# A graph layer pair: the second group of x transposed by TensorE too

## The chip, the cores and the metric

One Trainium2 chip, of which the kernel uses one core. The metric is the device time of one execution in microseconds (us), the median of several runs. Engines are named as the profile names them: PE is TensorE (PEld its weight loads), DVE is VectorE, ACT is ScalarE, POOL is GpSimd, SP is SyncE, which issues nearly all DMAs.

## The reference

`x` is 4096 by 256 (float32), `adj` is a symmetric 4096 by 4096 matrix of zeros and ones with ones on the diagonal. Two layers follow each other, each with a residual and a layer norm:

```python
# layer 0
node_att = softmax(x @ node_w, axis=0)
h = x @ edge_w
e = where(adj > 0, h @ h.T, -9e15)
out0 = adj * (node_att * softmax(e, axis=1)) @ (x @ weight) + bias
x = layernorm(x + out0)
# layer 1
A = adj + eye;  d = sum(A, axis=0) ** -0.5
out1 = tanh(((d[:, None] * A * d[None, :]) @ x) @ W.T + b)
x = layernorm(x + out1)
```

## The kernel before

Every float32 operand of a matmul is split into a high and a low float16 part; a product is then three matmuls (high by high, high by low, low by high). ACT writes the high part, DVE subtracts it from the whole and writes the low part.

**Start-up (0 to about 64 us).** x is worked on in 8 groups of 512 rows. For each group g, a projection (`project_h(g)`, 12 matmuls of 128x512) gives h transposed, and `project_support(g)` (two halves, each 12 matmuls of 128x257) gives the support and the node logits. Both need x transposed. Group 0 is transposed by TensorE in `project_first` (8 float32 transposes into the PSUM bank pair `E[1]`, L436), and ACT (`high_x0`, L809) and DVE (`low_x0`, L1037) split it out of PSUM. Groups 1 to 7 take another way: ACT and DVE split the rows in place (`high_x` L723, `low_x` L990) and SP sends both parts through two DMA transposes (`transpose_group`, L263 and L266). TensorE's order is written out by hand: `project_first`, `project_support(0)`, `project_h(1)`, `project_support(1)`, `project_h(2)`, `project_support(2)`, `project_h(3)`, `project_support(3)`, `project_h(4)` to `project_h(7)`, the scores of row block 0, the supports 4 to 7. SP's order is: loads of x group 0, of the edge weights, of w0, of node_w (256 separate elements), of x groups 1 and 2, the transposes of group 1, the loads 3 and 4, the transposes of group 2, and so on to group 7, then the loads of the first block of adj. A support half waits for the PSUM pair that the half two before it used (`sup_split`), a projection for the group two before it (`h_split`).

**First layer (about 64 to 723 us).** 32 row blocks of 128 rows, each cut in 4 pieces of 1024 columns. Per block: `scores` (48 matmuls, L479) into three PSUM pairs `E[0..2]`, so that piece 3 reuses `E[0]` and waits for the mask of piece 0 (`e_masked`); DVE adds the mask and takes the maximum (`mask_and_max`, L1068); ACT takes the exponentials (L773) and the high part (`high_part`, L783), DVE the low part (`low_part`, L1080); SP transposes each piece by DMA (`transpose_piece`); `product` (128 matmuls, L492 and L494) follows one block later. Meanwhile ACT turns the next block of adj into negatives and bytes (`negate`, `to_bytes`), DVE checks it (`check`), and after each second block SP stores the packed bytes to DRAM (`store_pair`, 1 MB). Blocks 2 and up run in loops, the first and last are written out.

**Change of layers (about 700 to 726 us).** SP issues, in order: the transposing load of packed row 0, `store_pair` of the last pair, the four pieces of the last block, two half loads of packed row 1, a wait for that store, and the loads of rows 2 and 3.

**Second layer (to the end).** `aggregate` (128x512 matmuls on the packed bytes, L537; L595 and L621 for the last blocks), `linear` (6 matmuls, L529), tanh on ACT, and on DVE the residual and the layer norm of each row block (`tail`). In `aggregate_last` TensorE waits after tile 25 for DVE's low part (`low_pair`, L1371) and then issues `linear(NB - 4, 4)`.

Of the kernel before, what the change touches and what calls it, by code (L numbers as in the profile page):

```python
# [5 lines left out]
P = 128  # L6
ALU = mybir.AluOpType
ACT = mybir.ActivationFunctionType
# [34 lines left out]
def split_path(nc, block, bad, flag, adj8, x, adj, w0, b0, node_w, edge_w, w1, b1, out):  # L43
# [17 lines left out]
    with ExitStack() as ctx:  # L61
# [6 lines left out]
        def sem(name):  # L68
            return ctx.enter_context(nc.semaphore("s_" + name))
# [101 lines left out]
        w_loaded = sem("w_loaded")  # L171
        eye_ready = sem("eye_ready")
        x0_turned = sem("x0_turned")
        x0_high = sem("x0_high")
# [82 lines left out]
        def _(sp):  # L257
            def load_group(g):
                sp.dma_start(x1[:, g * GR:(g + 1) * GR, :], x_groups[g]).then_inc(x_loaded[g], 16)

            def transpose_group(g):
                sp.wait_ge(x_high, g)
                sp.dma_start_transpose(xT[g][:, 0, :, :, :].rearrange("p r k n -> p (r k) n"), xs[(g - 1) % NX][:, 0, :]  # L263
                                       ).then_inc(xt_loaded[g], 16)
                sp.wait_ge(x_split, g)
                sp.dma_start_transpose(xT[g][:, 1, :, :, :].rearrange("p r k n -> p (r k) n"), xs[(g - 1) % NX][:, 1, :]  # L266
                                       ).then_inc(xt_loaded[g], 16)
# [94 lines left out]
            load_transposed(0, pair_rows(0))  # L362
            store_pair(NB - 1, pair_rows(NB // 2 - 1))
            for w in range(W):
                transpose_piece(NB - 1, 1, w)
            load_transposed_half(1, 0, at_half)
            load_transposed_half(1, 1, at_loaded[1])
            sp.wait_ge(u_stored, 16 * (NB // 2))
            for w in range(W):
                sp.wait_ge(pt_loaded[w], 16 * NB)  # L370
            for k in range(AB // 2, AB):
                load_transposed(k, pair_rows(k))

            def store_row(j, b, dest):
# [24 lines left out]
        def _(pe):  # L399
            terms = [(k, s, m) for k in range(KD) for s, m in ((0, 0), (0, 1), (1, 0))]  # L400

            def project_h(g):

                pe.wait_ge(xt_loaded[g], 32)
# [47 lines left out]

            project_first()
            pe.wait_ge(w_split, 2)
            project_support(0)
# [159 lines left out]
            def aggregate_last():  # L615

                pe.wait_ge(at_loaded[3], 8 * (NQ - 2) + 16)
                for k in range(KD):
                    for jj in range(NB):
                        for s in range(2):  # L620
                            last = nc.tensor.matmul(  # L621
                                HB[0][k][:, 0:2 * P], G[:, jj, s * D + k * P:s * D + (k + 1) * P],
                                AT8[:, 3, jj * 2 * P:(jj + 1) * 2 * P],
                                start=(jj == 0 and s == 0), stop=(jj == NB - 1 and s == 1))
                        if k == 0 and jj == 25:
                            pe.wait_ge(hb_split, 2 * NQ)
                            linear(NB - 4, 4)
                        if k == 1 and jj == 20:
                            pe.wait_ge(lin_biased, NB - 2)
                            pe.wait_ge(hb_split, 2 * NQ + 1)  # L630
                            last_linears(0, ((0, 0), (0, 1), (1, 2)))
                    last.then_inc(ag_done, 1)
                    if k == 0:
                        linear(NB - 3, 5)
                    else:
                        pe.wait_ge(hb_high, 2 * NQ + 2)
                        last_linears(1, ((0, 0), (0, 1)))
                        pe.wait_ge(hb_split, 2 * NQ + 2)
                        last_linears(1, ((1, 2),))
# [9 lines left out]
        def _(pool):  # L649
# [37 lines left out]
            pool.wait_ge(b_loaded[1], 16)  # L687
            pool.wait_ge(x_split, NG - 1)
            add_bias(0)
# [28 lines left out]
        def _(act):  # L718
            def high_x(g):
                act.wait_ge(x_loaded[g], 16)  # L720
                if g > NX:
                    act.wait_ge(xt_loaded[g - NX], 32)
                nc.scalar.activation(xs[(g - 1) % NX][:, 0, :], x1[:, g * GR:(g + 1) * GR, :].rearrange("p r d -> p (r d)"),  # L723
                                     ACT.Copy, scale=X_SCALE).then_inc(x_high, 1)
# [34 lines left out]

            def convert_half(n, b, h, first=False):  # L760

                act.wait_ge(a_loaded[h], 16 * (n + 1))
                for w in range(HW * h, HW * (h + 1)):
                    negate(n, w, first)
                to_bytes(n, b, h, first)
# [50 lines left out]
            act.wait_ge(w_loaded, 32)  # L816
# [19 lines left out]
            high_h(7)  # L836
            for g in range(3, 7):
                act.wait_ge(xt_loaded[g], 32)
# [6 lines left out]
            to_bytes(0, 0, 0, first=True)  # L845
            act.wait_ge(w_loaded, 48)
            nc.scalar.activation(w1_halves[0], w1_sb, ACT.Copy, scale=W1_SCALE).then_inc(w1_split, 1)
# [28 lines left out]
            stage(2, 0)  # L876
            weights(1, 1)
            with act.Fori(2, NB - 3, 2) as n0:
# [64 lines left out]
        def _(dve):  # L943
# [44 lines left out]
            def low_x(g):  # L988
                dve.wait_ge(x_high, g)
                nc.vector.scalar_tensor_tensor(  # L990
                    out=xs[(g - 1) % NX][:, 1, :], in0=x1[:, g * GR:(g + 1) * GR, :].rearrange("p r d -> p (r d)"),
                    scalar=X_SCALE, in1=xs[(g - 1) % NX][:, 0, :], op0=ALU.mult, op1=ALU.subtract).then_inc(x_split, 1)

# [46 lines left out]

            make_eye()
            low_x0(0)
            low_w(0, edge16, edge_sb, EDGE_SCALE)
            low_x0(1)
            low_w(1, w0n16, w0n, W0_SCALE)
            low_x(1)
            low_x(2)
# [183 lines left out]
            def step(n, b, before=2, last=False):  # L1231
# [5 lines left out]
                mask_and_max(n, b, 0, first=(n == 1) if first else False)  # L1237
                if before:
                    residual_2(n - 2, b)
                mask_and_max(n, b, 1, first=(n == 1) if first else False)  # L1240
# [5 lines left out]
                mask_and_max(n, b, 2, first=(n == 1) if first else False)  # L1246
                if before:
# [4 lines left out]
                row_scale_3(n - 1)  # L1252
                mask_and_max(n, b, 3, first=(n == 1) if first else False)
                row_max(n, b)
# [23 lines left out]

            step(2, 0, before=1)
            step(3, 1, before=1)  # L1280
# [834 lines left out]
```

## Time and profile before

| what | value |
|---|---|
| median of 3 runs | 975.31 us (975.07 to 976.87) |
| profiled execution | 977.78 us, of which its span 976.0 us |
| PE busy | 955.5 us (98% of the span) |
| DVE busy | 745.0 us (76%) |
| ACT busy | 612.3 us (63%) |
| DMA queue q1 | 181.17 MB, 76.4% of 16 engines |
| chain that ended last | PE 93%, DVE 3%, DMA 2%, ACT 1%, issue 1% |

The profile is of one execution. A row of its timeline gives start and length in us, engine, source line, operation, and in brackets how long the engine had been idle and what ended that. Lengths of matmuls include a pipelined end, so the distance of their starts is what counts.

### The profile page before, as it was taken

What the parts mean: (1) busy time and instruction counts of PE and PEld (TensorE: products, weight loads), DVE (VectorE), ACT (ScalarE), POOL (GpSimd) and SP (SyncE); (2) the same over time, 40 slices, a digit from 0 to 9 for tenths busy, and PEclk for the clock granted to TensorE, in tenths of its full rate; (3) what the DMA queues carried; (4) which work ended last, traced back from release to release, by engine and by line L of the source; (5) the groups of instructions that cost most, each with busy time, mean ns of one, the idle gap of its engine ahead of it and who ended that gap; (6) DMA issues with size and microseconds to landing.
All of it is one profiled execution on the core that took longest, in us unless ns stands there. A gap on an engine that the chain in (4) does not pass through costs nothing.

```text
span 976.0 us, 17099 instructions
## 1 busy us (share of the span) xinstructions
PE 955.5 (98%) x5272; PEld 513.7 (53%) x5272; DVE 745.0 (76%) x1896; ACT 612.3 (63%) x763; POOL 183.8 (19%) x495
## 2 busy tenths in 40 slices
PE   6999999999999999999999999999999999999996
PEld 4564555555555555555555555555554544444575
DVE  5789889898898988889898898988882444455376
ACT  4688887888887887887887888888851000000010
POOL 2020233131331313223132331314120000000000
PEclk9999999999999999999999999999999999999999
DMA  8969999998988989889998899989892344423401
GB/s 207 246 154 250 241 230 241 207 240 220 253 222 204 243 204 258 239 193 243 207 244 228 222 238 207 243 219 254 163 204 53 72 103 103 89 52 86 103 23 36
DMA packets 369956, 181.61 MB, mean 186 GB/s; under 512 B 350464, under 2 KB 359680, under 8 KB 359680
## 3 DMA queue, kind: packets, MB, share of 16 engines
q1 hardware_dynamic: 369920, 181.17, 76.4%
q8 instruction: 18, 0.29, 0.1%
q14 instruction: 18, 0.15, 0.1%
HBM read 72.35 MB, written 20.97 MB: 96 GB/s over the span
## 4 chain that ended last, share of the span: by engine, by line
PE 93%; DVE 3%; DMA 2%; ACT 1%; issue 1%; SPq 0%; DVEq 0%
PE s_E L479 34%; PE s_O L492 22%; PE s_E L537 19%; PE s_O L494 11%; PE s_E L409 2%; PE s_E L529 2%; PE s_E L621 1%; DMA s_x<-in_x_dram 1%; PE s_O L426 1%; DMA s_PT<-s_X 1%; PE s_E L426 1%; DVE s_nt L1140 0%; ACT s_M L773 0%; PE s_E L547 0%; DMA s_M<-s_PT 0%
## 5 line engine op out<-in xcount | busy, mean ns | idle before, releaser
L479 PE MATMUL s_E<-s_hT,s_hI 128*128 128x512 f16 x1536 | 336.9, 379 | 1.2 <-DVE s_piecemax L1068 1.2
L492 PE MATMUL s_O<-s_sup,s_PT 128*128 128x512 f16 x1024 | 334.6, 379 | 2.0 <-DMA s_PT<-s_X 2.0
L494 PE MATMUL s_O<-s_sup,s_PT 128*128 128x256 f16 x1024 | 279.1, 273 | 0.0
L479 PEld LDWEIGHTS s_E<-s_hT,s_hI 128*128 128x128 f16 x1536 | 150.1, 98 | 179.4 <-DVE s_piecemax L1068 1.7
L537 PE MATMUL s_E<-s_M,s_hT 128*128 128x512 fp8e4 x880 | 194.0, 379 | 0.0
L773 ACT ACTIVATE s_M<-s_M,s_negmax 128x1024 f32<-128x1024 f32 x128 | 145.5, 1137 | 47.8 <-DVE s_negmax L1075 47.8
L492 PEld LDWEIGHTS s_O<-s_sup,s_PT 128*128 128x128 f16 x1024 | 100.2, 98 | 123.2 <-issue 2.3
L1068 DVE CUSTOM_DVE_ANT_0 s_M<-s_E,s_negs 128x1024 f32<-128x1024 f32 x128 | 156.4, 1222 | 0.3 <-issue 0.3
L984 DVE SCALAR_TENSOR_TENSOR s_junk<-s_A 128x1024 f16<-128x1024 f32 x128 | 156.4, 1222 | 0.0
L783 ACT ACTIVATE s_M<-s_M 128x1024 f16<-128x1024 f32 x96 | 101.5, 1057 | 62.5 <-DVE s_M L1080 55.2
L537 PEld LDWEIGHTS s_E<-s_M,s_hT 128*128 128x128 f16 x880 | 86.1, 98 | 98.5
L749 ACT ACTIVATE s_negs<-s_A 128x1024 bf16<-128x1024 f32 x128 | 127.3, 1041 | 0.5 <-DMA s_A<-in_adj_dram 0.5
L1080 DVE SCALAR_TENSOR_TENSOR s_M<-s_M 128x1024 f16<-128x1024 f32 x96 | 122.9, 1280 | 5.1 <-ACT s_M L783 0.2
L757 ACT ACTIVATE s_U<-s_A 128x2048 uint8<-128x2048 f32 x64 | 121.4, 1897 | 0.0
L910 ACT ACTIVATE s_A<-s_A 128x256 f32<-128x256 f32 x32 | 13.3, 417 | 156.8 <-DVE s_A L1326 156.8
L494 PEld LDWEIGHTS s_O<-s_sup,s_PT 128*128 128x128 f16 x1024 | 100.2, 98 | 14.9
L671 POOL TENSOR_TENSOR s_nt<-s_ny 128x1 f32<-128x1 f32 x96 | 19.2, 200 | 457.1 <-DVE s_ny L1124 452.0
L1080 DVE SCALAR_TENSOR_TENSOR s_X<-s_M,s_X 128x1024 f16<-128x1024 f32 x32 | 39.2, 1225 | 60.9 <-ACT s_X L783 60.9
L1326 DVE SCALAR_TENSOR_TENSOR s_A<-s_E,s_dunscaled,s_b_sb 128x256 f32<-128x256 f32 x32 | 15.4, 483 | 88.3 <-PE s_E L529 87.9
L675 POOL TENSOR_TENSOR s_nt<-s_nt,s_consts 128x1 f32<-128x1 f32 x96 | 48.3, 504 | 7.7 <-POOL s_nt L673 0.2
L660 POOL TENSOR_TENSOR s_x<-s_x,s_b_sb 128x256 f32 (+1 forms) x32 | 38.0, 1193 | 32.6 <-DMA s_b_sb<-in_L_gnn_b_dram 32.6
L1093 DVE TENSOR_TENSOR s_colsum<-s_colsum,s_U 128x4096 uint16<-128x4096 uint16 x16 | 36.7, 2293 | 1.4
(145 smaller groups left out, 712.1 us busy)
## 6 DMA issues: line engine op xcount, KB each, us to landing
s_A<-in_adj_dram SPq DMA_DIRECT2D x64, 1024.0 KB, 5.2
adj<-s_U SPq DMA_DIRECT2D x16, 1024.0 KB, 5.1
s_x<-in_x_dram SPq DMA_DIRECT2D x8, 512.0 KB, 5.0
out_dram<-s_A SPq DMA_DIRECT2D x32, 128.0 KB, 1.7
s_PT<-s_M SPq DMA_TRANSPOSE x96, 4.5
s_PT<-s_X SPq DMA_TRANSPOSE x32, 4.5
s_M<-adj SPq DMA_TRANSPOSE x17, 7.0
s_PT<-in_L_gnn_edge_w_dram SPq DMA_DIRECT2D x1, 256.0 KB, 4.1
```

The source lines that it names most:

```text
L479: last = nc.tensor.matmul(E[w % NE][:, half * CH:(half + 1) * CH], hI[:, b, s, k, :], hT[:, m, k, col:col + CH], start=(n == 0), stop=(n = ...
L492: nc.tensor.matmul(O[b][:, :], PT[:, w, t * P:(t + 1) * P], sup[:, j, :], start=(j == 0), stop=False)
L494: last = nc.tensor.matmul(O[b][:, 0:D], PT[:, w, PC + t * P:PC + (t + 1) * P], sup[:, j, 0:D], start=False, stop=(j == NB - 1))
L537: last = nc.tensor.matmul(HB[b][k], G[:, jj, s * D + k * P:s * D + (k + 1) * P], AT8[:, 2 * b:2 * b + 2, jj * 2 * P:(jj + 1) * 2 * P], sta ...
L675: nc.gpsimd.tensor_tensor(t, t, consts15[:, 0:1], ALU.add).then_inc(newton, 1)
L749: nc.scalar.activation(negs[:, w, :], A[:, w // HW, (w % HW) * PC:(w % HW + 1) * PC], ACT.Copy, bias=NEG_BIG, scale=-NEG_BIG).then_inc(neg ...
L757: nc.scalar.activation(U_lanes[:, h * HALF:(h + 1) * HALF, b], A[:, h, :], ACT.Copy, scale=BYTE_ONE).then_inc(u_ready, 1)
L773: nc.scalar.activation(M[:, b, w * PC:(w + 1) * PC], M[:, b, w * PC:(w + 1) * PC], ACT.Exp, bias=negmax[:, b:b + 1], scale=1.0, accum_out= ...
L783: nc.scalar.activation(HL[b][w][:, 0:PC], M[:, b, w * PC:(w + 1) * PC], ACT.Copy, scale=P_SCALE).then_inc(p_high, 1)
L984: nc.vector.scalar_tensor_tensor(out=junk[:, w % 2, :], in0=a, scalar=1.0, in1=a, op0=ALU.is_equal, op1=ALU.not_equal, accum_out=unequal[: ...
L1068: nc.vector.tensor_tensor_reduce(out=M[:, b, w * PC:(w + 1) * PC], in0=E[w % NE], in1=negs[:, w, :], scale=1.0, scalar=-3.0e38, op0=ALU.ad ...
L1080: nc.vector.scalar_tensor_tensor(out=HL[b][w][:, PC:2 * PC], in0=M[:, b, w * PC:(w + 1) * PC], scalar=P_SCALE, in1=HL[b][w][:, 0:PC], op0= ...
```

## The change

- `transpose_group(1)` is gone from SP. TensorE gets `turn_second`: 8 transposes of x group 1 into `E[1]`, between `project_first` and `project_support(0)`. ACT and DVE split them out of PSUM into `xT[1]` (one instruction each, in the places of `high_x(1)` and `low_x(1)`), and `project_h(1)` waits for that.
- node_w is loaded from ACT's queue at its start, not by SP between w0 and x group 1. SP waits for x group 0 before it issues the load of group 2; the loads 3 and 4 follow at once.
- ACT makes the high part of the edge weights ahead of that of x group 0, DVE their low part likewise.
- Block 2: ACT's `negate(2, 0)` stands ahead of `high_part(1, 1, 3)`, DVE's `mask_and_max(2, 0, 0)` between `low_part(1, 1, 2)` and `low_part(1, 1, 3)` instead of behind all of `check(2, ...)`. Blocks 2 and 3 are written out on ACT.
- At the change of layers `store_pair(NB - 1)` stands behind the four pieces and the two half loads, and the wait for it behind the loads of rows 2 and 3.
- In `aggregate_last` the wait and `linear(NB - 4, 4)` stand after tile 29 instead of 25.

```diff
             load_group(0)
             sp.dma_start(edge_sb, edge_w.rearrange("(k p) d -> p k d", p=P)).then_inc(edge_loaded, 16)
             sp.dma_start(w0n[:, :, 0:D], w0.rearrange("(k p) d -> p k d", p=P)).then_inc(w_loaded, 16)
-            sp.dma_start(w0n[:, :, D:D + 1], node_w.rearrange("(k p) d -> p k d", p=P),
-                         allow_slow_non_contiguous=True).then_inc(w_loaded, 16)
             load_group(1)
+            sp.wait_ge(x_loaded[0], 16)
+            sp.sem_inc(sp_passed, 1)
             load_group(2)
-            transpose_group(1)
             load_group(3)
             load_group(4)
             transpose_group(2)
...
             load_transposed(0, pair_rows(0))
-            store_pair(NB - 1, pair_rows(NB // 2 - 1))
             for w in range(W):
                 transpose_piece(NB - 1, 1, w)
             load_transposed_half(1, 0, at_half)
             load_transposed_half(1, 1, at_loaded[1])
-            sp.wait_ge(u_stored, 16 * (NB // 2))
+            store_pair(NB - 1, pair_rows(NB // 2 - 1))
...
+            def turn_second():
+                pe.wait_ge(x_loaded[1], 16)
+                for r in range(GR):
+                    for k in range(KD):
+                        last = nc.tensor.transpose(E[1][:, (r * KD + k) * P:(r * KD + k + 1) * P],
+                                                   x1[:, GR + r, k * P:(k + 1) * P], turn_eye)
+                last.then_inc(x0_turned, 1)
...
             project_first()
+            turn_second()
             pe.wait_ge(w_split, 2)
             project_support(0)
...
-                        if k == 0 and jj == 25:
+                        if k == 0 and jj == 29:
                             pe.wait_ge(hb_split, 2 * NQ)
                             linear(NB - 4, 4)
...
-            high_x0(0)
+            act.dma_start(w0n[:, :, D:D + 1], node_w.rearrange("(k p) d -> p k d", p=P),
+                          allow_slow_non_contiguous=True).then_inc(node_loaded, 16)
             act.wait_ge(edge_loaded, 16)
             nc.scalar.activation(edge16[:, 0, :, :], edge_sb, ACT.Copy, scale=EDGE_SCALE).then_inc(w_high, 1)
+            high_x0(0)
             high_x0(1)
...
-            high_x(1)
+            act.wait_ge(x0_turned, 3)
+            nc.scalar.activation(xT[1][:, 0, :, :, :].rearrange("p r k n -> p (r k n)"), E[1], ACT.Copy, scale=X_SCALE
+                                 ).then_inc(x0_high, 1)
...
-            weights(1, 1)
+            act.wait_ge(negmax_ready, 2)
+            exps(1, 1, 0)
+            for w in range(1, W):
+                exps(1, 1, w)
+                high_part(1, 1, w - 1)
+            act.wait_ge(a_loaded[0], 16 * 3)
+            negate(2, 0)
+            high_part(1, 1, W - 1)
...
-            low_x(1)
+            dve.wait_ge(x0_high, 3)
+            nc.vector.scalar_tensor_tensor(
+                out=xT[1][:, 1, :, :, :].rearrange("p r k n -> p (r k n)"), in0=E[1], scalar=X_SCALE,
+                in1=xT[1][:, 0, :, :, :].rearrange("p r k n -> p (r k n)"), op0=ALU.mult, op1=ALU.subtract
+                ).then_inc(x0_split, 1)
...
-            for w in range(W):
-                low_part(1, 1, w)
-                check(2, w)
+            low_part(1, 1, 0)
+            check(2, 0)
+            low_part(1, 1, 1)
+            check(2, 1)
+            low_part(1, 1, 2)
+            mask_and_max(2, 0, 0)
+            low_part(1, 1, 3)
+            check(2, 2)
+            check(2, 3)
```

## Rows read from the trace of the kernel before

**Rows 1.** Waits of TensorE in the whole span: total, times, longest (us)
```profile
PE s_E L409 <- DMA s_M<-s_PT: 2.6, 1, 2.6
PE s_O L492 <- DMA s_PT<-s_X: 2.0, 1, 2.0
PE s_E L479 <- DVE s_piecemax L1068: 1.2, 1, 1.2
PE s_E L529 <- DVE s_A L1371: 0.3, 1, 0.3
```

**Rows 2.** Timeline of TensorE, start-up: start, length, operation, idle before
```profile
4.41 1.94 PE L436 MATMUL s_E<-s_y,s_x 128*128 128x128 f32 x8 [4.41 <-DMA s_x<-in_x_dram]
6.71 3.73 PE L449 MATMUL s_E<-s_M,s_X 128*128 128x512 f16 x12 [0.35 <-ACT s_X L814]
...
10.27 1.49 PE L426 MATMUL s_O<-s_PT,s_M 128*128 128x257 f16 x12
...
22.56 2.75 PE L409 MATMUL s_E<-s_M,s_X 128*128 128x512 f16 x12
```

**Rows 3.** The chain of waits between 3 and 21 us: start, length, what
```profile
12.48 3.21 DMA s_M<-s_PT
15.74 4.32 PE s_E L409 x12
```

**Rows 4.** Forms of two lines: count, duration min/median/max in ns, first and last start
```profile
L436 PE MATMUL s_E<-s_y,s_x x8: 421/421/448, 4.4 to 5.9; 128*128 128x128 f32 x8
...
L409 PE MATMUL s_E<-s_M,s_X x84: 376/379/634, 15.7 to 43.2; 128*128 128x512 f16 x84
```

**Rows 5.** Two stretches: length, busy by engine (instructions), PEclk, DMA share, GB/s
```profile
8.70:10.20 1.50, 1.50 (x8) 0.68 (x7) 0.69 (x1) 0.72 (x2) 0.00 (x0) 1.00 0.16 56
...
17.00:18.00 1.00, 1.00 (x4) 0.45 (x3) 0.00 (x0) 0.00 (x0) 0.00 (x0) 0.50 1.04 332
```

**Rows 6.** Timeline of ACT and DVE, start-up
```profile
8.59 0.63 ACT L817 ACTIVATE s_PT<-s_PT 128x514 f16<-128x514 f32 x1 [1.45 <-DMA s_PT<-in_L_gnn_node_w_dram]
...
10.00 1.06 ACT L723 ACTIVATE s_PT<-s_x 128x1024 f16<-128x1024 f32 x1 [0.78 <-DMA s_x<-in_x_dram]
...
12.34 1.01 ACT L728 ACTIVATE s_hT<-s_E 128x1024 f16<-128x1024 f32 x1
...
13.61 1.22 DVE L996 SCALAR_TENSOR_TENSOR s_hT<-s_E,s_hT 128x1024 f16<-128x1024 f32 x1
...
14.75 0.69 DVE L1005 SCALAR_TENSOR_TENSOR s_sup<-s_O,s_sup 128x512 f16<-128x512 f32 x1
```

**Rows 7.** Timeline of SP's queue: low parts of group 2 and of group 7
```profile
16.65 2.94 SPq L266 DMA_TRANSPOSE s_M<-s_PT  x1
...
37.51 1.34 SPq L266 DMA_TRANSPOSE s_M<-s_PT  x1
```

**Rows 8.** Timeline of blocks 2 and 3: mask of piece 0, TensorE's piece 3
```profile
93.39 1.22 DVE L1068 CUSTOM_DVE_ANT_0 s_M<-s_E,s_negs 128x1024 f32<-128x1024 f32 x1
94.67 2.76 PE L479 MATMUL s_E<-s_hT,s_hI 128*128 128x512 f16 x12 [1.19 <-DVE s_piecemax L1068]
...
113.16 1.22 DVE L1068 CUSTOM_DVE_ANT_0 s_M<-s_E,s_negs 128x1024 f32<-128x1024 f32 x1
```

**Rows 9.** Timeline at the change of layers, SP and TensorE
```profile
704.47 0.50 SPq L286 DMA_DIRECT2D adj<-s_U  x1
...
711.84 0.38 PE L492 MATMUL s_O<-s_sup,s_PT 128*128 128x512 f16 x1 [1.96 <-DMA s_PT<-s_X]
```

**Rows 10.** The chain of waits there, one row
```profile
705.85 5.85 DMA s_PT<-s_X
```

**Rows 11.** DMA issues of the page: count, median us to landing
```profile
s_PT<-s_X SPq DMA_TRANSPOSE x32, 4.5
```

**Rows 12.** Timeline of the last aggregation: TensorE's wait, DVE's last early tail
```profile
955.54 0.83 PE L529 MATMUL s_E<-s_w,s_A 128*128 128x256 f16 x6 [0.33 <-DVE s_A L1371]
...
965.20 0.41 DVE L1149 TENSOR_SCALAR s_A<-s_y,s_meanvar,s_ny 128x256 f32<-128x256 f32 x1
```

More of the change, by code:

```diff
@@ L172, in split_path @@
         eye_ready = sem("eye_ready")
+        node_loaded = sem("node_loaded")
         x0_turned = sem("x0_turned")
@@ L261, in transpose_group @@
             def transpose_group(g):
-                sp.wait_ge(x_high, g)
-                sp.dma_start_transpose(xT[g][:, 0, :, :, :].rearrange("p r k n -> p (r k) n"), xs[(g - 1) % NX][:, 0, :]
+                sp.wait_ge(x_high, g - 1)
+                sp.dma_start_transpose(xT[g][:, 0, :, :, :].rearrange("p r k n -> p (r k) n"), xs[g - 2][:, 0, :]
                                        ).then_inc(xt_loaded[g], 16)
-                sp.wait_ge(x_split, g)
-                sp.dma_start_transpose(xT[g][:, 1, :, :, :].rearrange("p r k n -> p (r k) n"), xs[(g - 1) % NX][:, 1, :]
+                sp.wait_ge(x_split, g - 1)
+                sp.dma_start_transpose(xT[g][:, 1, :, :, :].rearrange("p r k n -> p (r k) n"), xs[g - 2][:, 1, :]
                                        ).then_inc(xt_loaded[g], 16)
@@ L372, in _ @@
                 load_transposed(k, pair_rows(k))
+            sp.wait_ge(u_stored, 16 * (NB // 2))
             def store_row(j, b, dest):
@@ L400, in _ @@
             terms = [(k, s, m) for k in range(KD) for s, m in ((0, 0), (0, 1), (1, 0))]
+            def turn_second():
[5 more added lines that the diff above has]
+                last.then_inc(x0_turned, 1)
             def project_h(g):
-                pe.wait_ge(xt_loaded[g], 32)
+                if g == 1:
+                    pe.wait_ge(x0_split, 3)
+                else:
+                    pe.wait_ge(xt_loaded[g], 32)
                 if g >= 2:
@@ L687, in _ @@
             pool.wait_ge(b_loaded[1], 16)
-            pool.wait_ge(x_split, NG - 1)
+            pool.wait_ge(x_split, NG - 2)
             add_bias(0)
@@ L758, in to_bytes, with convert_half @@
                                      ).then_inc(u_ready, 1)
-            def convert_half(n, b, h, first=False):
+            def convert_half(n, b, h, first=False, ahead=0):
                 act.wait_ge(a_loaded[h], 16 * (n + 1))
-                for w in range(HW * h, HW * (h + 1)):
+                for w in range(HW * h + ahead, HW * (h + 1)):
                     negate(n, w, first)
@@ L836, in _ @@
             high_h(7)
-            for g in range(3, 7):
+            for g in range(4, 8):
                 act.wait_ge(xt_loaded[g], 32)
@@ L845, in _ @@
             to_bytes(0, 0, 0, first=True)
-            act.wait_ge(w_loaded, 48)
+            act.wait_ge(w_loaded, 32)
             nc.scalar.activation(w1_halves[0], w1_sb, ACT.Copy, scale=W1_SCALE).then_inc(w1_split, 1)
@@ L876, in _ @@
             stage(2, 0)
-            weights(1, 1)
-            with act.Fori(2, NB - 3, 2) as n0:
+            act.wait_ge(negmax_ready, 2)
[6 more added lines that the diff above has]
+            high_part(1, 1, W - 1)
+            convert_half(2, 0, 0, ahead=1)
+            convert_half(2, 0, 1)
+            stage(3, 1)
+            weights(2, 0)
+            normalise(0, 0)
+            convert(3, 1)
+            stage(4, 0)
+            weights(3, 1)
+            normalise(1, 1)
+            with act.Fori(4, NB - 3, 2) as n0:
                 for b in range(2):
@@ L988, in low_x @@
             def low_x(g):
-                dve.wait_ge(x_high, g)
+                dve.wait_ge(x_high, g - 1)
                 nc.vector.scalar_tensor_tensor(
-                    out=xs[(g - 1) % NX][:, 1, :], in0=x1[:, g * GR:(g + 1) * GR, :].rearrange("p r d -> p (r d)"),
-                    scalar=X_SCALE, in1=xs[(g - 1) % NX][:, 0, :], op0=ALU.mult, op1=ALU.subtract).then_inc(x_split, 1)
+                    out=xs[g - 2][:, 1, :], in0=x1[:, g * GR:(g + 1) * GR, :].rearrange("p r d -> p (r d)"),
+                    scalar=X_SCALE, in1=xs[g - 2][:, 0, :], op0=ALU.mult, op1=ALU.subtract).then_inc(x_split, 1)
             def low_h(g):
@@ L1226, in _, with step @@
             add_columns(1)
-            for w in range(W):
-                low_part(1, 1, w)
-                check(2, w)
-            def step(n, b, before=2, last=False):
+            low_part(1, 1, 0)
[7 more added lines that the diff above has]
+            check(2, 3)
+            def step(n, b, before=2, last=False, masked=False):
                 o = 1 - b
@@ L1236, in step @@
                     residual_1(n - 2, b)
-                mask_and_max(n, b, 0, first=(n == 1) if first else False)
+                if not masked:
+                    mask_and_max(n, b, 0)
                 if before:
                     residual_2(n - 2, b)
-                mask_and_max(n, b, 1, first=(n == 1) if first else False)
+                mask_and_max(n, b, 1)
                 if before:
@@ L1245, in step @@
                     moments_2(n - 2, b, first)
-                mask_and_max(n, b, 2, first=(n == 1) if first else False)
+                mask_and_max(n, b, 2)
                 if before:
@@ L1252, in step @@
                 row_scale_3(n - 1)
-                mask_and_max(n, b, 3, first=(n == 1) if first else False)
+                mask_and_max(n, b, 3)
                 row_max(n, b)
@@ L1277, in degree_step @@
                                                  HM_SCALE / (G_SCALE * BYTE_VALUE * W1_SCALE), None, ALU.mult))
-            step(2, 0, before=1)
+            step(2, 0, before=1, masked=True)
             step(3, 1, before=1)
```

9 lines of the change are left out of this document (4 added, 5 removed).

## The prediction, made before the changed kernel ran

> **What bounds the kernel now.** The page says TensorE is busy for 98% of the span, so I read its waits first [rows 1]: whatever is not in that list can only matter by making TensorE wait. The list has four entries that this change touches: 2.6 us before the second projection, 2.0 us before the product of the last row block, 1.2 us in the scores of block 2, 0.3 us in the last aggregation. Between 94.7 and 709.9 us TensorE waits for nothing, so what it wins at the start arrives at the change of layers unless a new wait appears.
>
> Next I read the timeline of the start-up. TensorE transposes group 0 from 4.41 us, projects it from 6.71, does the first support from 10.27 in two halves of 1.33 us each, and is through at 12.94 (its last end, which the pipeline draws out, is 13.1) [rows 2]. Then it waits for the DMA transposes of group 1, whose low part is issued at 12.48 and lands 3.21 us later, and the projection that starts at 15.74 takes 4.32 us [rows 3], while the same 12 matmuls take 2.75 with the pipelined end, some 2.6 net, at 22.56 [rows 2]. The reason stands in the stretch 17 to 18 us: a granted clock of 0.50 of full speed, so 1.2 GHz instead of 2.4 [rows 5]; the longest of these matmuls is 634 ns against a median of 379 [rows 4]. So the missing transposes cost twice: 2.65 us of idling and 4.32 - 2.59 = 1.73 us of slow clock after it.
>
> **The change part by part.**
>
> *Start-up.* Removed: 2.65 + 1.73 = 4.38 us. ACT now makes the high edge weights before the first piece of x; TensorE waited for them by 0.35 us [rows 2], and as the first copy of x is now second, I take 0.15 back (bounds 0 and 0.35). Together 4.5.
>
> Added on TensorE: 8 float32 transposes. The 8 of group 0 start 213 ns apart (1.5 us from first to last) and last 421 ns each [rows 4]. They ran just after an idle start, and 421 - 213 = 208 is what a slow 128x512 matmul has beyond its own 427 ns of columns (634 - 427 = 207), while a fast one has 379 - 216 = 163. So they were at the slow clock, and at the fast one I expect 107 to 120 ns each: 0.95 us for 8 (bounds 0.85 and 1.7, the slow rate). Is x group 1 there by 10.1 us? ACT got it at 9.98 [rows 6], but in 8.7 to 10.2 us the DMA engines moved only 56 GB/s [rows 5]: the bytes were nearly all over, and a few engines were late. I blame the 256 single elements of node_w, issued ahead of it in the same queue, for which ACT waited until 8.59 [rows 6]. They go to another queue, and group 2 is held back until group 0 has landed. So x group 1 comes earlier than 9.98, and `turn_second` doesn't wait: it runs from 10.1 to 11.05, the first support to 13.7.
>
> Added on ACT and DVE: nothing, the copies replace others. From the end of the transposes, ACT needs 1.01 us and DVE 1.22 [rows 6]; with semaphore times that is 11.2 to 12.25 and 12.25 to 13.5. `project_h(1)` can start at 13.7, just uncovered. If the cover fails by some tenths, that is the price, one for one. Behind it DVE has `low_x(2)` (1.2), `low_h(0)` (1.2) and the first half of the support (0.7 and the logits): 13.5 + 1.2 + 1.2 + 0.8 = 16.7, while TensorE is ready for the first half of support 1, which needs that PSUM pair, at 13.7 + 2.6 = 16.3. What is late next is DVE, by 0.35 us. Balance: 4.5 - 0.95 - 0.35 = 3.2 to 3.3; `project_h(2)` starts at 19.4 instead of 22.6.
>
> It needs the transposes of group 2 by then. Before, the low part was issued at 16.65 and held SP for 2.94 us [rows 7], behind the loads of groups 3 and 4. These now go out at about 5 us, and the transposes are issued at 13.4 and 14.8. With 3.2 us to land [rows 3] they are there at 18.0, 1.4 us in time. The later groups are paced by TensorE itself, through `high_h` and `low_x`; the last low part goes at 37.5 [rows 7] and is 3.5 us before its use, so it needs to shift with the rest, and SP has two transposes less to issue. I let the 3.3 us pass in full (bounds 1.0, where group 2 or 7 is late, and 4.2).
>
> A rule of the Trainium skill speaks against the added transposes ("TensorE: Matmul & The Clock Gate", Part 4): a transpose does not count as activity of the array in the way a matmul does, so a burst of them could let the clock fall. The trace of before disagrees so far: after the 8 transposes of group 0 the matmuls ran slow for 2.0 us (6.71 to 8.7), after the bare wait at 15.74 for 3.3 us, so the transposes had helped. By the rule, the clock would be low in support 0 and the second projection; that is the third rival below.
>
> *Block 2.* TensorE waited 1.19 us for the mask of piece 0, which DVE did from 93.39 to 94.6 [rows 8]. The mask now stands before one `low_part` and two `check`, each over 1.15 us, so it ends at about 90.8 and the wait goes. What is late next: DVE's total work to the end of block 2 is the same, so block 3 comes no earlier on DVE while TensorE is 1.19 us earlier. There the mask starts at 113.16 and ends at 114.4 [rows 8]; TensorE wants it 7.8 us after its block start (three pieces), at 115.6 before, 114.4 now. That is a margin of nothing, and I book 1.1 us (bounds 0.5 and 1.2).
>
> *Change of layers.* The last block's piece 0 was issued at 705.85, took 5.85 us [rows 10] and let TensorE wait 1.96 us; the 1 MB store stood ahead of it since 704.47 [rows 9]. The same transfer takes 4.5 us in the median [rows 11]. 5.85 - 4.5 = 1.35 is the gain at least if nothing else is slow; without the store there is less than usual in the queue, but the 1 MB load of packed row 0 is still there. I take 1.6 (bounds 0.5 and 1.96). The pieces 1 to 3 are paced by DVE's `low_part`, not by this. The half loads are issued earlier than before, the loads of rows 2 and 3 behind the store have some 25 us until `aggregate(1)`; I cost them at nothing.
>
> *Last aggregation.* Four tiles are 4 x 2 x 0.11 = 0.9 us; DVE was 0.33 us late [rows 12], so the wait goes: 0.33. Behind it, DVE's two tails must end before its low part of the last pair. They ended at 965.6 [rows 12], 0.8 us before that; the later `linear` shifts them by at most 0.15. Nothing is lost (bounds 0 and 0.33).
>
> Sum: 3.3 + 1.1 + 1.6 + 0.3 = 6.3 us. Against the profiled execution (977.78, span 976.0 and 1.8 around it) that is 971.5; the median of the runs is 2.5 lower, 975.31, and so I predict 969.0.
>
> **The rivals.**
>
> 1. *The DMA transposes take the place of the ones removed.* Group 2, or one of the later ones, lands later than TensorE wants it, and TensorE idles and gets the slow clock again. For it: the transposes of group 2 took SP 2.94 us [rows 7], and DMA is at a share of 1.04 at 17 us [rows 5]. Against it: the loads ahead of it are over by then. A wait of 1.0 us with the slow clock behind it (1.73) leaves 0.6 of the 3.3: 971.7.
>
> 2. *Slower: node_w comes late.* On ACT's queue it shares the DMA engines with 2.5 MB of x and weights. Support 0 needs it: from its landing L, ACT 0.63, DVE 0.7, both halves and the projection at a clock that has fallen: the second projection ends at L + 1.4 + 2.7 + 2.6 + 1.7 = L + 8.4, against 20.06 before. With the 3.0 us of the other parts, the kernel is slower than before from L = 14.7 on. At L = 17 it is 975.31 + 2.3 = 977.6. Against it: node_w is now issued first of all, and in the middle of the queue it landed at 8.59 [rows 6].
>
> 3. *The clock falls by the transposes.* Support 0 (2.7 us) and part of the projection at half rate. Priced by the stretch that was slow before, 1.7 us is lost once more: 970.7.
>
> 4. *The blocks of the first layer don't let it pass.* DVE or the adj loads were the true limit between 46 and 95 us, and the waits come back as TensorE arrives earlier. The start gain is halved and block 2 gives nothing: 975.31 - 1.6 - 1.9 = 971.8.
>
> **How the numbers follow.** Forecast 0.68, rival 1 0.11, rival 2 0.03, rival 3 0.06, rival 4 0.12. A measurement here can tell 0.2%, or 1.95 us, from no change. The forecast's own bounds are 4.5 to 7.5 us of gain, so 967.8 to 970.8; to take in rivals 1, 3 and 4 the range goes up to 972.2, and down to 967.5. Faster by over 0.2% (below 973.4): the forecast and rivals 1, 3 and 4 but for their worst ends, 0.94. Within 0.2%: 0.03. Slower: rival 2 at its price, 0.03.
>
> **What would show it.** The list of TensorE's waits after: no entry of a DMA before L409, none of L1068 or below 0.2 us, the one of L492 below 0.6 us, none of L1371. The granted clock is 1.00 from 13 to 20 us. 8 more transposes within 1 us from about 10.1 us; `project_h(1)` from 13.7 and `project_h(2)` from 19.4. If `project_h(2)` starts at 19.4 but the block scores after 90 us are not 4.4 us earlier, rival 4 is right. I am wrong in the main if a DMA of group 2 or 3 appears in the list, or node_w before ACT's high part of w0 later than 9 us.

## The result

| kernel | median, us | ratio to before, 95% interval |
|---|---|---|
| before | 975.83 (975.07 to 977.02, 7 runs) | |
| changed | 972.38 (971.95 to 973.62, 7 runs) | 0.9964 (0.9953 to 0.9976) |
| changed, once more on another occasion | 973.39 (972.46 to 973.85, 8 runs) | 0.9971 (0.9961 to 0.9982) |

The change makes the kernel 2.6 to 3.5 us faster. The prediction was 969.0 us, a gain of 6.3, with a range up to 972.2: right in sign, 1.8 to 2.4 times too large in size, and outside its own range, by 0.2 us in the first measurement and by 1.2 in the second.

The two profiled executions don't show the miss: their spans are 976.0 before and 970.1 after, a difference of 5.9 us. The waits of TensorE in the changed kernel:

```profile
PE s_E L448 <- DMA s_x<-in_x_dram: 5.6, 1, 5.6
PE s_O L505 <- DMA s_PT<-s_X: 0.6, 1, 0.6
PE s_E L622 <- ACT s_A L959: 0.5, 1, 0.5
PE s_E L542 <- DVE s_A L1363: 0.2, 1, 0.2
```

All four waits of [rows 1] that the change aimed at are gone or shorter. But the first row is new: before, TensorE waited 4.41 us for x group 0 [rows 2]; now 5.6.

The timeline of TensorE in the changed kernel, to be laid beside [rows 2]:

```profile
5.63 1.94 PE L448 MATMUL s_E<-s_y,s_x 128*128 128x128 f32 x8 [5.63 <-DMA s_x<-in_x_dram]
7.51 3.39 PE L461 MATMUL s_E<-s_M,s_X 128*128 128x512 f16 x12
10.73 1.04 PE L407 MATMUL s_E<-s_y,s_x 128*128 128x128 f32 x8
11.61 1.50 PE L438 MATMUL s_O<-s_PT,s_M 128*128 128x257 f16 x12
12.94 1.49 PE L438 MATMUL s_E<-s_PT,s_M 128*128 128x257 f16 x12
14.27 2.75 PE L421 MATMUL s_E<-s_M,s_X 128*128 128x512 f16 x12
...
19.77 2.75 PE L421 MATMUL s_E<-s_M,s_X 128*128 128x512 f16 x12
```

The 8 new transposes (L407) take 0.88 us from their start to the start of the support. The second projection starts without a wait for data and takes 2.75 us, not 4.32 [rows 3]. `project_h(2)` starts at 19.77, where 19.4 had been forecast.

### The profile page after: what moved, and what is told of

Same layout as the page of the kernel before. It is cut to its first block, busy times and chain, and to the rows that moved or that the text cites. A ratio compares the mean times of both kernels' runs of the same rounds, so it can differ in the third digit from the quotient of the medians.

```text
span 970.1 us, 17103 instructions
## 1 busy us (share of the span) xinstructions
PE 954.2 (98%) x5280; PEld 514.3 (53%) x5280; DVE 744.6 (77%) x1896; ACT 612.1 (63%) x763; POOL 183.1 (19%) x495
## 4 chain that ended last, share of the span: by engine, by line
PE 85%; DVE 3%; issue 1%; DMA 1%; ACT 1%; SPq 0%; DVEq 0%
PE s_E L492 30%; PE s_O L505 21%; PE s_E L550 19%; PE s_O L507 10%; PE s_E L542 2%; PE s_E L634 1%; PE s_E L608 1%; DVE s_junk L1016 1%; DMA s_PT<-s_X 0%; DMA s_PT<-s_M 0%; DVE s_M L1104 0%; PE s_E L560 0%; SPq L327 0%; ACT s_M L784 0%; DVE s_X L1116 0%
## 5 line engine op out<-in xcount | busy, mean ns | idle before, releaser
L492 PE MATMUL s_E<-s_hT,s_hI 128*128 128x512 f16 x1536 | 336.9, 379 | 0.1
L505 PE MATMUL s_O<-s_sup,s_PT 128*128 128x512 f16 x1024 | 334.6, 379 | 0.6 <-DMA s_PT<-s_X 0.6
L492 PEld LDWEIGHTS s_E<-s_hT,s_hI 128*128 128x128 f16 x1536 | 150.1, 98 | 178.2 <-DVE s_piecemax L1104 0.6
L505 PEld LDWEIGHTS s_O<-s_sup,s_PT 128*128 128x128 f16 x1024 | 100.2, 98 | 121.7 <-issue 1.0
L684 POOL TENSOR_TENSOR s_nt<-s_ny 128x1 f32<-128x1 f32 x96 | 19.4, 202 | 454.7 <-DVE s_ny L1160 449.7
L688 POOL TENSOR_TENSOR s_nt<-s_nt,s_consts 128x1 f32<-128x1 f32 x96 | 46.2, 482 | 7.7 <-POOL s_nt L686 0.2
```

What stands on the lines that cost most here:

```text
L492: last = nc.tensor.matmul(E[w % NE][:, half * CH:(half + 1) * CH], hI[:, b, s, k, :], hT[:, m, k, col:col + CH], start=(n == 0), stop=(n = ...
L505: nc.tensor.matmul(O[b][:, :], PT[:, w, t * P:(t + 1) * P], sup[:, j, :], start=(j == 0), stop=False)
L688: nc.gpsimd.tensor_tensor(t, t, consts15[:, 0:1], ALU.add).then_inc(newton, 1)
```

## The experiments

Twelve runs followed, each timed beside the kernel before; two of them repeat kernels already measured. In each, two things are read: the time, and where TensorE stands in the start-up.

**The kernel before, a second profile.** No edit.

> The kernel before, once more, for a second profiled execution. Theory A: its start-up varies from run to run (when the data lands, and how long TensorE's clock stays at half after its wait for the transposes), and the execution profiled first was 2 us on the long side. Then this profile has a span near 974.0, and the 2 us are missing between 0 and 23 us: the second projection starts before 15.7, or takes less than 4.3 us, or project_h(2) starts at 21 instead of 22.6; everything behind has the same distances. Rival theory B: the profiled execution is longer than the others as such. Then this span is 976 again, with 4.3 us for the second projection. Ratio to before 1.000 in both.

Measured: 975.91 us, ratio 1.0001 (0.9992 to 1.0010); span 973.3, where the first profile had 976.0. TensorE's start-up in this second profile of the kernel before:

```profile
10.34 1.49 PE L426 MATMUL s_O<-s_PT,s_M 128*128 128x257 f16 x12
...
14.00 2.76 PE L409 MATMUL s_E<-s_M,s_X 128*128 128x512 f16 x12 [0.84 <-DMA s_M<-s_PT]
...
20.16 2.76 PE L409 MATMUL s_E<-s_M,s_X 128*128 128x512 f16 x12 [0.73 <-DMA s_M<-s_PT]
...
26.30 2.76 PE L409 MATMUL s_E<-s_M,s_X 128*128 128x512 f16 x12 [0.72 <-DMA s_M<-s_negs]
```

The same kernel waits 0.84 us before the second projection, not 2.65, and the 12 matmuls run at full pace. In return it waits 0.7 us each before the third and the fourth, which in the first profile had no wait: there TensorE came so late that the DMA transposes had caught up. What differs is when x lands. ACT got group 1 at 8.31 here, at 10.00 in [rows 6] (the second row is group 2):

```profile
8.31 1.06 ACT L723 ACTIVATE s_PT<-s_x 128x1024 f16<-128x1024 f32 x1 [0.74 <-DMA s_x<-in_x_dram]
9.67 1.06 ACT L723 ACTIVATE s_PT<-s_x 128x1024 f16<-128x1024 f32 x1 [0.31 <-DMA s_x<-in_x_dram]
```

The wait before the last product, 1.96 us in [rows 9], is 0.6 here, though the store still stands ahead of the piece:

```profile
PE s_E L409 <- DMA s_M<-s_PT: 1.6, 2, 0.8
PE s_E L479 <- DVE s_piecemax L1068: 1.2, 1, 1.2
PE s_E L409 <- DMA s_M<-s_negs: 0.7, 1, 0.7
PE s_O L492 <- DMA s_PT<-s_X: 0.6, 1, 0.6
```

So the first profile showed two long waits that this one doesn't; the wait of 1.2 in block 2 is the same in both. How common such an execution is can only be told roughly: the first profile took 977.78 us, one of the 11 executions timed here 977.98, and none of the 72 that were timed beside the experiments more than 977.03. Why x lands late in some executions stays open. ACT's wait for node_w, where it has one, ends late together with the one for group 1 (at 8.59, 8.34, 7.78 and 7.62 us in four profiles, group 1 always 1.4 to 1.5 us behind), so node_w may hold group 1 up, or both may be held up by something else.

**The changed kernel, a second profile.** No edit.

> The changed kernel once more. Theory A: start-up within 0.5 us of the first profile (first transposes at 5.6 us, project_h(2) at 19.8), span 970 to 971, ratio 0.9964. Rival: x group 0 landed at 5.6 by chance and lands at 4.4 here; then all is 0.5 to 1.2 us earlier.

Measured: 973.39 us, ratio 0.9971; span 971.4. Group 0 is late again (5.48); the first projection took 3.94 us instead of 3.39, `project_h(2)` starts at 20.29, and a DMA transpose costs 0.5 us before the sixth projection. The first profile of the changed kernel was its fastest execution (971.95), that of the kernel before (977.78) slower than all its 7 timed ones. Their difference of 5.8 us was never that of the medians.

**The start-up part alone.** `block 2`, the store and the last `linear` as before.

> Only the start-up part of the change (TensorE transposes group 1, node_w on ACT's queue, order of the loads); block 2, the store and the last linear as before. By the two first profiles this part is worth 2.8 us (project_h(2) at 19.8 instead of 22.6), so about 973.0. Theory A, by which ordinary runs of before lose 2 us less in the start-up than the profiled one: only 0.5 to 1.2 us, about 975, ratio 0.999. Its trace has TensorE waits of 1.2 us before the scores of block 2, about 2.0 before the last product and 0.3 in the last aggregation.

Measured: 974.75 us, ratio 0.9986 (0.9977 to 0.9995), 1.2 us faster. First transposes at 5.55, `project_h(2)` at 20.06; the waits of 1.2 (L492), 0.6 (L505) and 0.4 us (L542) are there. The 3.3 us of the prediction's largest term are some 1.2 (0.5 to 2.2 by the interval).

**The other three parts alone.** Start-up as before.

> Only the other three parts (mask of block 2 earlier, store behind the pieces, linear after tile 29), start-up as before. By the two first profiles 1.1 + 1.4 + 0.3 = 2.8 us (a bit more at the very end), so about 973.0, ratio 0.997, under theory A and B alike. Rival: these parts pay only when the start-up is early; then 974.5 or more.

Measured: 973.66 us, ratio 0.9977 (0.9968 to 0.9986), 2.3 us faster with 0.9 us of uncertainty. The waits of L479 and L1371 are gone from the list. Start-up and rest together make 3.5 us; the whole change brought 2.6 beside the same runs of the kernel before and 3.5 in its first measurement. With an uncertainty of 0.9 us in each part, the two agree, but no more can be said from the medians.

**One edit: node_w loaded from ACT's queue.**

```diff
-            sp.dma_start(w0n[:, :, D:D + 1], node_w...).then_inc(w_loaded, 16)
...
+            act.dma_start(w0n[:, :, D:D + 1], node_w...).then_inc(node_loaded, 16)
             high_x0(0)
```

> The kernel before with one edit: node_w first on ACT's queue. Theory N: first transposes at 5.5 instead of 4.4, group 1 is split some tenths earlier than 10.0, since node_w is no longer ahead of it; the second projection, which waits for DMA transposes anyway, moves by under 1 us, so the time is between 975.3 and 976.5. Rival: first transposes at 4.4, the lateness comes from other parts of the change.

Measured: 975.58 us, ratio 1.0000 (0.9991 to 1.0009). TensorE's first transposes start at 5.64 us: the lateness comes with this edit alone.

```profile
5.64 1.94 PE L435 MATMUL s_E<-s_y,s_x 128*128 128x128 f32 x8 [5.64 <-DMA s_x<-in_x_dram]
```

It costs the old start-up nothing that can be measured: the second projection starts at 15.28 without a wait, between the 14.00 and 15.74 of the other profiles of this start-up, where it waited for DMA transposes.

**The changed kernel with node_w back on SP's queue** (called node_on_sp below), between w0 and x group 1, where it had been.

> The changed kernel, but node_w is loaded by SP between w0 and x group 1, as before the change. Theory N: first transposes at 4.4; but if node_w holds up what stands behind it in its queue, group 1 lands at about 9.9 as before, ACT has node_w at 8.6, and turn_second starts at 10.3 with little or no wait: the time is within 0.5 us of node_behind. Rival (the prediction's reason for moving it): group 1 is late by more than 0.5 us after 10.3 and the time is that of the changed kernel or worse.

Measured: 971.66 us (971.46 to 971.97), ratio 0.9956 (0.9942 to 0.9970): 4.2 us faster than before and 0.7 to 1.7 us faster than the changed kernel in its two measurements. The stretch from 3.0 to 4.4 us (length, busy by engine, PEclk, DMA share, GB/s) in the changed kernel:

```profile
3.00:4.40 1.40, 0.00 (x0) 0.00 (x0) 0.36 (x3) 0.00 (x0) 0.00 (x0) 1.00 0.74 167
```

and with node_w on SP's queue:

```profile
3.00:4.40 1.40, 0.00 (x1) 0.04 (x1) 0.36 (x3) 0.00 (x0) 0.00 (x0) 1.00 1.02 339
```

While the single elements of node_w (272 packets) go through a second queue beside x group 0, the DMA engines move half as much. Behind x group 0 in one queue they don't delay it: TensorE starts at 4.40 and has its group 1 in time.

```profile
4.40 1.94 PE L450 MATMUL s_E<-s_y,s_x 128*128 128x128 f32 x8 [4.40 <-DMA s_x<-in_x_dram]
6.63 3.58 PE L463 MATMUL s_E<-s_M,s_X 128*128 128x512 f16 x12 [0.29 <-ACT s_M L822]
10.04 1.04 PE L409 MATMUL s_E<-s_y,s_x 128*128 128x128 f32 x8
```

**The changed kernel with node_w on ACT's queue, but only once x group 0 has landed.**

```diff
+            act.wait_ge(x_loaded[0], 16)
             act.dma_start(w0n[:, :, D:D + 1], node_w...).then_inc(node_loaded, 16)
```

> The changed kernel, but ACT waits for x group 0 before it issues the load of node_w. In three profiles of kernels with node_w first on ACT's queue, TensorE's first transposes start at 5.5 to 5.6 us, in three without it at 4.3 to 4.4. Theory N (its 256 single elements hold x group 0 up by 1.1 us): first transposes at 4.4 again, project_h(2) 0.5 to 1.1 us earlier than in the changed kernel (19.2 or so), 0.5 to 1.0 us faster than it, about 972.2, ratio to before 0.996. Rival: group 0 is late for another cause of the new order (the loads behind it); then 5.5 again and the time of the changed kernel, 973.0. Or: TensorE starts earlier but then waits for the DMA transposes of groups 2 to 5 by as much more; then 973.0 too, with the waits in the list.

Measured: 973.72 us, ratio 0.9978 (0.9968 to 0.9987). My expectation, 972.2, was half right: group 0 is there at 4.46, but the wait on ACT also holds its table load back. ACT's copy of x comes later, TensorE waits 1.05 us for it, its first projection takes 4.65 us, and the gain is lost again:

```profile
4.35 0.52 ACTq L824 DMA_DIRECT2D s_PT<-in_L_gnn_node_w_dram  x1
4.90 1.28 ACT L827 ACT_TABLE_LOAD   x1 [4.90 <-DMA s_x<-in_x_dram]
...
10.68 0.63 ACT L832 ACTIVATE s_PT<-s_PT 128x514 f16<-128x514 f32 x1 [2.88 <-DMA s_PT<-in_L_gnn_node_w_dram]
```

node_w now lands at 10.68, 6.3 us after its issue. The support weights are split at 12.2; TensorE isn't stopped by that, since it runs `turn_second` from 11.94 to 12.81.

**One edit: the store behind the pieces and half loads.**

> The kernel before with one edit: the last store behind the pieces and half loads. The prediction booked 1.6 us for it from one execution in which the piece took 5.85 us and TensorE waited 1.96. In two later profiles with the store ahead TensorE waited only 0.6 there, as much as without it. Theory S (the long wait was a rare event; the piece is bound by something else): wait of 0.6 us, time equal to before within 0.3 us, ratio 1.000. Rival (it is worth what was predicted in most runs): ratio 0.9984 or less.

Measured: 975.53 us, ratio 0.9996 (0.9987 to 1.0005). TensorE waits 0.6 us, as with the store ahead. The chain of waits has one row for the piece, here and in the start-up part alone, where the store is ahead:

```profile
705.35 4.45 DMA s_PT<-s_X
```

```profile
703.70 4.46 DMA s_PT<-s_X
```

4.45 and 4.46 us: a store 3.4 us ahead costs the piece nothing. In [rows 9] it stood 1.4 us ahead of the piece, since SP issued the transposing load of row 0 late, at 699.20. With the store still ahead, the start-up part alone has it 3.4 us ahead of the piece:

```profile
695.48 4.67 SPq L352 DMA_TRANSPOSE s_M<-adj  x1
700.28 0.50 SPq L287 DMA_DIRECT2D adj<-s_U  x1
703.70 1.91 SPq L327 DMA_TRANSPOSE s_PT<-s_X  x1
```

In the first profile SP had waited 3.2 us for the last transposed piece of the block before, against 2.1 in the second and 2.0 in the start-up part alone. So something was late there before the store was even issued. Why it was late stays open, how often it happens too, and whether the store 1.4 us ahead added to the piece's 5.85 us in that one execution.

**Group 1 through DMA transposes again**, with the order of the edge weights and the three later parts kept.

> The three later parts of the change and the order of the edge weights, but group 1 goes through the DMA transposes as before: against node_on_sp this undoes the transposing by TensorE and the order of the loads that goes with it. Theory: waits of 0.8 to 1.6 us before the second projection and 0.4 to 0.9 before the third and fourth, the fifth projection about 2 us later than in node_on_sp: 973.6, ratio 0.9977. Rival (TensorE's transposes are worth what was predicted, 3.3 us): 975.

Measured: 973.77 us, ratio 0.9981 (0.9972 to 0.9990); 2.1 us slower than node_on_sp, which was timed on another occasion, and 1.8 slower than the kernel without the hold (below), timed on the same one. That is about what the transposes by TensorE are worth once node_w doesn't delay group 0. Its profiled execution (975.07, its slowest) met the rare case; two more of its 11 executions took about as long (974.86 and 975.05), the other 8 at most 973.96:

```profile
11.27 1.49 PE L426 MATMUL s_E<-s_PT,s_M 128*128 128x257 f16 x12
15.41 4.20 PE L409 MATMUL s_E<-s_M,s_X 128*128 128x512 f16 x12 [2.65 <-DMA s_M<-s_PT]
```

The expected wait was 0.8 to 1.6; it was 2.65, with the slow matmuls behind it, just as in [rows 3]. So that case is no fluke of one profile. In the 7 profiles with `turn_second` it doesn't occur.

**The long wait made on purpose**: in the kernel before, the transposes of group 1 are issued only after x group 4 has landed.

> The kernel before, but the DMA transposes of group 1 are issued only after x group 4 has landed. It forces the long wait that the first profile of before showed by chance. Theory C (a wait of 2.6 us or more ahead of the second projection also costs the clock, one of under 1.6 doesn't): a wait of 4 to 7 us before L409, granted clock 0.50 behind it and 4.3 us instead of 2.75 for its 12 matmuls; slower than before by the wait beyond 1.2 us plus 1.7, so 979 to 982. Rival: no slow clock (2.75 us for the 12), only the wait: 977 to 980.

Measured: 979.35 us, ratio 1.0038 (1.0024 to 1.0051). The wait is 4.62 us and the granted clock is 0.50, 1.2 GHz, until the matmuls have been through:

```profile
17.75 5.04 PE L411 MATMUL s_E<-s_M,s_X 128*128 128x512 f16 x12 [4.62 <-DMA s_M<-s_PT]
```

```profile
18.00:20.00 2.00, 2.00 (x6) 0.75 (x5) 0.00 (x0) 0.00 (x0) 0.00 (x0) 0.50 0.94 176
```

5.04 instead of 2.75 us for the 12 matmuls: the price of the clock in the prediction is confirmed in kind; by the distance of starts it is 1.6 us in the first profile of before and 2.3 here. In none of the profiles with a wait of 0.84, 1.00 or 1.56 us before this projection is there a slow matmul behind it; in the three with 2.65, 2.65 and 4.62 there is.

**Without the hold of x group 2**, otherwise node_on_sp.

```diff
             load_group(1)
-            sp.wait_ge(x_loaded[0], 16)
-            sp.sem_inc(sp_passed, 1)
             load_group(2)
```

> node_on_sp without SP's wait for x group 0 ahead of the load of group 2. Theory of the prediction (the hold lets group 1 land earlier): group 1 is not needed before 10.0 us and lands by then anyway, so nothing moves: within 0.3 us of node_on_sp. Rival: the loads 2 to 4, now 1 us earlier in the queue, hold up group 0, edge or group 1: first transposes after 4.6 or turn_second with a wait, 0.3 us or more slower.

Measured: 971.96 us, ratio 0.9962 (0.9946 to 0.9977), 0.3 us from node_on_sp, which this can't tell from nothing. First transposes at 4.47, `turn_second` at 10.27, right behind the projection. The hold does nothing that can be seen.

**TensorE warmed up**, otherwise node_on_sp.

```diff
+                pe.wait_ge(zeros_ready, 1)
+                for n in range(7):
+                    nc.tensor.matmul(E[2][:, 0:CH], junk[:, 0, 0:P], junk[:, 0, 0:CH], start=True, stop=True)
...
+            nc.vector.memset(junk[:, 0, 0:CH], 0.0).then_inc(zeros_ready, 1)
             make_eye()
```

> node_on_sp (the changed kernel with node_w back on SP's queue) plus 7 matmuls of 128x512 on zeros into an unused PSUM pair, before x group 0 lands; they compute nothing that is read. In node_on_sp the 12 matmuls of the first projection took 3.58 us, in other profiles up to 4.85, against 2.75 at the full clock. Theory W (the clock is up when they begin): 2.8 to 3.0 us for them, turn_second at 9.2 to 9.5 instead of 10.04, everything behind it 0.5 to 0.8 us earlier as long as x group 1 has landed and the DMA transposes keep up: 971.0, ratio 0.995. Rival: the DMA transposes of groups 2 to 5 limit the start-up now; then a wait before a projection takes the gain and the time is that of node_on_sp, 971.7.

Measured: 970.86 us (970.65 to 971.81), ratio 0.9952 (0.9939 to 0.9966): the fastest kernel of this study, 1.1 us below the kernel without the hold, timed on the same occasion, and 0.8 below node_on_sp, timed on another. The first projection runs at full pace:

```profile
1.19 3.17 PE L449 MATMUL s_E<-s_junk 128*128 128x512 f16 x7 [1.19 <-DVE s_junk L1081]
4.49 1.51 PE L457 MATMUL s_E<-s_y,s_x 128*128 128x128 f32 x8
6.34 2.75 PE L470 MATMUL s_E<-s_M,s_X 128*128 128x512 f16 x12 [0.34 <-ACT s_M L830]
8.93 1.04 PE L410 MATMUL s_E<-s_y,s_x 128*128 128x128 f32 x8
```

That the first matmuls are slow without this is read from the distance of their starts, not from the granted clock. In the kernel before, 5 of them ran between 7.0 and 8.7 us, where 8 ran in the next 1.5 us [rows 5], and the granted clock is shown as 1.00 in both stretches:

```profile
7.00:8.70 1.70, 1.70 (x5) 0.56 (x4) 1.06 (x2) 0.25 (x2) 0.00 (x0) 1.00 0.85 296
```

`turn_second` starts 1.1 us earlier than in node_on_sp. Not all of it arrives: at the change of layers a second wait, of 0.6 us, stands beside the known one.

```profile
PE s_O L515 <- DMA s_PT<-s_M: 0.6, 1, 0.6
PE s_O L515 <- DMA s_PT<-s_X: 0.5, 1, 0.5
```

## Why the prediction was wrong, step by step

**The bound.** Right: TensorE's waits are what counts. What failed was to take each wait's length from one execution. The prediction's range allowed for steps that go wrong, not for a kernel before whose own profile was 2 us slower than its median. It even noted that difference, 977.78 against 975.31, and subtracted the whole gain from the median all the same. As far as the profiles show, those 2.5 us belonged to the very waits that it was pricing: the two spans of before are 2.7 us apart, 1.5 ahead of the scores of block 0 and 1.2 behind, where the wait at the change of layers is 1.4 us shorter in the second. The range, too, was narrower than its terms: their own bounds add up to a gain of 2.0 to 7.7 us, which holds both measurements.

**Removed at the start, 4.38 us.** Mis-sized. 2.65 and 1.73 us were the rare case. In five other profiles in which group 1 goes through the DMA transposes the wait was 0 (with node_w on ACT's queue, where TensorE itself came late), 0.84, 1.00, 1.56 and, once more, 2.65 us. In those with a short wait the third and fourth projections waited another 0.4 to 0.9 each, which the change removes as well and which the first profile didn't show. All of this has passed when the scores of block 0 start. They start at 43.47 us in the first profile of before and between 41.99 and 42.97 in three others with its start-up; with the changed start-up they start at 40.68, 41.32 and 42.01. Pairs of single profiles thus give anything from 0 to 2.8 us; the start-up part alone measured 1.2. The order of the edge weights, booked at 0.2 us, gave little: where group 0 is in time, TensorE still waits 0.2 to 0.3 us in three profiles of four, where it had waited 0.35 before.

**Added at the start, 0.95 us, and DVE, 0.35 us.** Right: the transposes take 0.88 us at the fast clock, and the copies on ACT and DVE were just covered. The first half of support 1 starts at 17.10, 0.24 us after TensorE could have started it, behind DVE's work. `project_h(2)` was to start at 19.4 and did at 19.77.

**node_w, booked at no cost.** Wrong: it was not nothing. I moved it in my reckoning off the way of group 1 and didn't ask what it does to group 0, which now shared the engines with it: 1.1 us later in all four profiles with node_w first on ACT's queue (5.48 to 5.64 against 4.32 to 4.49 in the ten others). Rival 2 had its eye on the right transfer and the wrong victim: ACT had node_w by 8.10, in time. The low 56 GB/s in [rows 5] that I laid on node_w is 23 GB/s in the second profile of before, in which group 1 had come 1.7 us earlier; it was the quiet after the loads, no proof.

**Block 2, 1.1 us.** Right in mechanism and size: TensorE's wait before piece 3, 1.2 us, is in every profile without this part and in none with it. From the start of block 2's scores to that of block 4's it is 42.88 us in the first profile of before and 41.77 in the changed kernel's, so 1.1 us are won. Block 3 takes a little back, as the prediction's margin of nothing said: its 48 matmuls take 10.77 us instead of 10.52 in each profile with this part. This part was not timed alone.

**Change of layers, 1.6 us.** The step that failed outright: measured 0.3 us, within its uncertainty nothing. Outside the first profile, the piece takes 4.5 us with or without the store ahead, and TensorE waits 0.6 either way. The median of the page [rows 11] had said 4.5; the prediction took the deviation of one transfer for the effect of the store.

**Last aggregation, 0.3 us.** Right, and a little small: the wait is gone in the changed kernel, and from the first matmul of the last aggregation to the linear behind it (L609, now L622) it is 12.89 us instead of 13.39. A wait in brackets leaves out the pipelined end of the matmul ahead of it, so by the distance of starts it costs more.

**The clock and the added transposes.** The third rival didn't come about: the projection behind `turn_second` and the first support took 2.75 us in every profile with these transposes, and the granted clock from 13 to 20 us was 1.00. By the rule of the Trainium skill ("TensorE: Matmul & The Clock Gate", Part 4) a transpose doesn't count as activity of TensorE the way a matmul does. These traces don't bear out the loss that the rival drew from it: about 0.9 us of transposes between matmuls didn't cost the clock.

**What lies behind the start-up.** Rival 4, that the blocks of the first layer don't let the gain pass, is refuted by the spans. Whatever the start-up did, the time from the start of block 0's scores to the end stays the same but for the parts that were changed there:

| profile | start-up | scores of block 0, us | from there to the end, us |
|---|---|---|---|
| before, first | old | 43.47 | 932.5 |
| before, second | old | 41.99 | 931.3 |
| group 1's transposes late | old | 46.19 | 931.3 |
| start-up part alone | changed | 41.32 | 931.2 |
| changed, first | changed | 40.68 | 929.4 |
| changed, second | changed | 42.01 | 929.4 |
| node_on_sp | changed | 40.40 | 929.7 |
| TensorE warmed up | changed | 38.89 | 930.0 |

The first row has the long wait at the change of layers, the last row the second wait there.

Rival 1 came about only in a small way: a DMA transpose lets TensorE wait 0.5 us before the sixth projection in the second profile of the changed kernel, and 0.2 in the start-up part alone.

**The sum for ordinary executions.** Start-up 1.2, block 2 1.1, last linear 0.5, store 0 to 0.3: 2.8 to 3.1 us, against 2.6 and 3.5 measured.

## What to carry to other kernels

Before a wait in a profile is priced, ask how far this execution was from the median: if it lies 2 us above, some of its waits are likely longer than usual, and a gain that is priced from them belongs to the profiled time, not to the median. A second profile of the unchanged kernel would have shown it for both large terms, the start-up and the change of layers. The start of one fixed stage, here the scores of block 0, tells how much of a change in the start-up arrives. A tiny transfer of single elements isn't free because it has a queue of its own: put it behind what the first instruction waits for, and an engine that would idle for its first data can be kept busy meanwhile so that its first real matmuls run at full pace.

## What the runs showed of the hardware

- With the 272 packets of node_w first in a second queue, the DMA engines moved half as much while x group 0 was landing (167 against 339 GB/s between 3.0 and 4.4 us), and it was 1.1 us later. With node_w in the same queue behind it, group 0 was there at 4.40, as early as with node_w held back until it had landed (4.46). Whether the second queue does it, the single elements, or the place ahead of the weights, no run separates.
- The 12 matmuls of the first projection, the same in each kernel, took between 3.39 and 4.85 us in the profiles; with TensorE kept busy from 1.2 us on they took 2.75. The granted clock is shown as 1.00 in either case.
- ACT's table load stands behind a wait and a DMA that are written ahead of ACT's first operation: it moved from 0.73 to 4.90 us.
